# Attention halves without a loop, with part of the row sums added by DMA

**Profile.** How to read it: one execution, slowest core, us unless ns; L and a number is a source line. 1 busy time by engine, 2 the same in 40 slices (tenths; PEclk the granted TensorE clock), 3 DMA queues, 4 the chain that set the end, 5 groups by cost and what they waited for, 6 DMA issues and landing times. The chain is left out here.

```text
span 3268.6 us, 57485 instructions
## 1 busy us (share of the span) xinstructions
PE 3106.9 (95%) x16048; PEld 2007.7 (61%) x16048; DVE 2185.5 (67%) x3728; ACT 1555.7 (48%) x2955; POOL 1782.6 (55%) x1355
## 2 busy tenths in 40 slices
PE   6999999789999999999999999999984999999998
PEld 5888888545554555445455554454533888888887
DVE  4544454387777777777777777777724677777775
ACT  2222222146666666666566666666652334433442
POOL 0000000059988898889888988898972122222220
PEclk8999999879999999999999999999996999999999
DMA  5555555423231313131313132323203232233221
GB/s 182 206 205 205 193 205 179 155 70 102 67 92 58 100 56 101 56 102 56 101 56 102 56 93 65 96 62 88 70 12 102 77 103 83 71 103 103 78 76 52
DMA packets 212988, 330.23 MB, mean 101 GB/s; under 512 B 43137, under 2 KB 78025, under 8 KB 212873
## 3 DMA queue, kind: packets, MB, share of 16 engines
q1 hardware_dynamic: 212872, 329.07, 32.2%
HBM read 209.20 MB, written 118.10 MB: 100 GB/s over the span
## 5 line engine op out<-in xcount | busy, mean ns | idle before, releaser
L717 DVE TENSOR_REDUCE b_neg_part<-b_m 128x1 f32<-128x512 f32 x2048 | 1256.2, 679 | 455.3 <-PE b_m L608 455.1
L657 POOL TENSOR_TENSOR b_acc<-b_acc,b_prob 128x512 f32<-128x512 f32 x1024 | 1274.3, 1280 | 4.8 <-ACT b_prob L698 4.8
L698 ACT ACTIVATE b_prob<-b_score 128x512 f32<-128x512 f32 x2048 | 1049.0, 623 | 401.4 <-PE b_score L572 367.8
L572 PE MATMUL b_score<-b_q_stack,b_k_stack 99*128 99x512 f32 x2048 | 859.4, 421 | 37.1 <-ACT b_prob L698 30.6
L608 PE MATMUL b_m<-b_k_stack,b_q_stack 97*128 97x512 f32 x2048 | 839.0, 414 | 21.5 <-DMA b_k_stack<-mask_rows 21.3
L572 PEld LDWEIGHTS b_score<-b_q_stack,b_k_stack 99*128 99x128 f32 x2048 | 389.3, 190 | 422.7 <-issue 221.6
L584 PE MATMUL b_out<-b_prob,b_v_in 128*32 128x512 f32 x4096 | 514.6, 622 | 1.2 <-ACT b_prob L698 1.2
L608 PEld LDWEIGHTS b_m<-b_k_stack,b_q_stack 97*128 97x128 f32 x2048 | 397.5, 194 | 121.0 <-DVE b_neg_part L717 44.4
L657 POOL TENSOR_TENSOR b_acc<-b_prob 128x512 f32<-128x512 f32 x256 | 322.6, 1280 | 213.2 <-ACT b_prob L698 213.2
L271 POOL TENSOR_TENSOR a_rstd<-a_variance,a_power 128x4 f32<-128x4 f32 x16 | 16.2, 1011 | 520.4 <-DVE a_variance L321 520.4
L584 PEld LDWEIGHTS b_out<-b_prob,b_v_in 128*32 128x32 f32 x4096 | 109.5, 112 | 253.3 <-issue 183.3
(11 more groups left out here) (85 smaller groups left out, 2838.8 us busy)
## 6 DMA issues: line engine op xcount, KB each, us to landing
b_q_stack<-q_half SPq DMA_DIRECT2D x384, 128.0 KB
b_k_stack<-k_half SPq DMA_DIRECT2D x384, 128.0 KB
q_half<-a_q_out SPq DMA_DIRECT2D x32, 1024.0 KB, 6.1
k_half<-a_k_out SPq DMA_DIRECT2D x32, 1024.0 KB, 5.4
a_x_in<-in_x_dram SPq DMA_DIRECT2D x16, 1024.0 KB, 7.9
a_c_in<-in_ctx_dram SPq DMA_DIRECT2D x16, 1024.0 KB, 5.7
v_rows<-a_v_out SPq DMA_DIRECT2D x64, 256.0 KB, 2.9
b_v_in<-v_rows SPq DMA_DIRECT2D x32, 512.0 KB, 4.3
```

What stands on the lines that cost most here:

```text
L572: nc.tensor.matmul(place_bank(n, u)[:], k_stack[p][:, h, kc * P:(kc + 1) * P], q_stack[p][:, r % 2, h, :], start=True, stop=True).then_inc ...
L657: nc.gpsimd.tensor_tensor(total[:, h, :], prob[0][:, h, :] if kc == 1 else total[:, h, :], prob[kc][:, h, :], ALU.add).then_inc(pool_added, 1)
L698: nc.scalar.activation(prob[kc][:, h, :], place_bank(n, u)[:], ACT.Exp).then_inc(read_out, 1)
L717: nc.vector.tensor_reduce(neg_part[odd][:, j, col:col + 1], bank[:], mybir.AxisListType.X, ALU.max, negate=True).then_inc(m_free, 1)
```

**Starting point.**

| | before |
|---|---|
| median of 3 runs | 3282.38 us (3272.19 to 3283.9) |
| profiled execution | 3270.64 us, span 3268.6 us |
| TensorE matmuls busy | 3106.9 us (95%) |
| VectorE busy | 2185.5 us (67%) |
| GpSimd busy | 1782.6 us (55%) |
| ScalarE busy | 1555.7 us (48%) |
| attention window 1490 to 1990 us: TensorE, GpSimd, VectorE busy | 490.04, 453.60, 370.58 us |
| same window: granted TensorE clock, DMA share | 0.98, 0.27 |

**Reference program.**

```python
q = split_heads(layernorm(x) @ Wq.T); k = split_heads(ctx @ Wk.T); v = split_heads(ctx @ Wv.T)
scores = einsum('bhqd,bhkd->bhqk', q, k) / sqrt(32)
attn = softmax(where(mask, scores, -inf))
x = x + einsum('bhqk,bhkd->bhqd', attn, v).merged_heads @ Wo.T
xn = layernorm(x); prev = shifted_by_one_position(xn)
r = sigmoid((mu_r * xn + (1 - mu_r) * prev) @ W_r.T)
k = square(relu((mu_k * xn + (1 - mu_k) * prev) @ W_k.T))
out = x + r * (k @ W_v.T)
```

**Modification.** The 64 halves are written out in Python for every engine, in place of 4 + loop of 14 x 4 + 4. GpSimd now adds five chunks into `acc` (`ADDED = 5`); chunks 5 and 6 are added to it by two accumulating DMAs that GpSimd issues (`JOINED = 2`), and `make_sums` multiplies `acc` and the last chunk alone. Queries are loaded by half (`load_q`) and keys by head (`load_k`), each with semaphores of its own. The maxima run 14 tiles ahead in place of 20. The copy of the turned maxima moves from ScalarE to VectorE, and their combination is one reduction.

```diff
-        AHEAD = 20
-        SUM_STEP = 2
-        GATHER_AT = 5
-        BEFORE_SUMS = SUM_STEP * PER + GATHER_AT
-        ADDED = 6
+        LAG = 5
+        AHEAD = 14
+        GATHER_AT = 4
+        BEFORE_SUMS = U - 8 + GATHER_AT
+        ADDED = 5
+        JOINED = 2
...
-        def halves(eng, half):
-            for r in range(4):
-                half(0, r)
-            with eng.Fori(1, NH // 4 - 1) as i:
-                for r in range(4):
-                    half(i, r)
-            for r in range(4):
-                half(NH // 4 - 1, r)
...
+            def load_q(g, j):
+                p = g % 2
+                for row, s in enumerate((0, 0, 1)):
+                    sp.dma_start(q_stack[p][row * DH:(row + 1) * DH, j, :, :].bitcast(F32),
+                                 q_half[s][g, :, j * BLK:(j + 1) * BLK].rearrange("(h d) t -> d h t", h=HG)
+                                 ).then_inc(q_loaded[p][j], 16)
...
+            def half(n):
+                g = n // 2
+                if n > 0:
+                    sp.wait_ge(scored, place(n - 1, U - 1) + 1)
+                    if n % 2 == 1 and g + 2 < NG:
+                        load_q(g + 2, 0)
+                    if n % 2 == 0 and g + 1 < NG:
+                        for h in range(HG):
+                            load_k(g + 1, h)
+                        load_q(g + 1, 1)
...
-            def make_sums(n, odd):
-                pe.wait_ge(pool_added, (n + 1) * A)
+            def make_sums(n):
+                bank = score[sums_place(n) % RING]
+                pe.wait_ge(joined[JOINED - 1], (n + 1) * 16)
                 pe.wait_ge(read_out, sums_place(n) - (RING - 1))
-                parts = [acc[odd]] + prob[ADDED:]
+                parts = [acc[n % 2]] + prob[ADDED + JOINED:]
...
+            def join(n, s):
+                if s == 0:
+                    pool.wait_ge(pool_added, n * A + A)
+                else:
+                    pool.wait_ge(joined[s - 1], n * 16 + 16)
+                pool.wait_ge(read_out, place(n, (ADDED + s + 1) * HG - 1) + 1)
+                nc.gpsimd.dma_start(acc[n % 2][:], prob[ADDED + s][:], accum_op=ALU.add).then_inc(joined[s], 16)
+
+            for n in range(NH):
+                if n > 1:
                     pool.wait_ge(scored, sums_place(n - 2) + 1)
-                total = acc[r % 2]
+                total = acc[n % 2]
                 for kc in range(1, ADDED):
+                    if kc == 2 and n > 0:
+                        join(n - 1, 1)
                     for h in range(HG):
                         pool.wait_ge(read_out, place(n, kc * HG + h) + 1)
...
-            halves(pool, half)
+                join(n, 0)
+            join(NH - 1, 1)
...
                         if kc < ADDED:
-                            act.wait_ge(pool_added, n * A + (HG * max(kc, 1) - A))
+                            act.wait_ge(pool_added, (n - 1) * A + HG * max(kc, 1))
+                        elif kc < ADDED + JOINED:
+                            act.wait_ge(joined[kc - ADDED], n * 16)
...
-                    dve.wait_ge(max_high, n + (ahead + 1))
+                    if t > 0:
+                        dve.wait_ge(max_set, t * 32)
+                    nc.vector.tensor_copy(max_half[0][:], bank[0:COLS, 0:P]).then_inc(max_high, 1)
+                    dve.wait_ge(max_high, t + 1)
```

More of the change, by code:

```diff
@@ L385, in attend @@
         MRING = 4
-        AHEAD = 20
-        TURN = TILES - AHEAD + 5
-        ENTRIES = TILES + 1
-        PER = U // 4
-        GATHER_AT = 5
-        SUM_STEP = 2
-        BEFORE_SUMS = SUM_STEP * PER + GATHER_AT
-        PLACES = U + 1
-        ADDED = 6
+        LAG = 5
+        AHEAD = 14
+        BLOCKS = 4
+        PER = U // BLOCKS
+        CHUNKS = KC // BLOCKS
+        GATHER_AT = 4
+        BEFORE_SUMS = U - 8 + GATHER_AT
+        ADDED = 5
+        JOINED = 2
         A = HG * (ADDED - 1)
         RAW_AT = GATHER_AT + 1
-        COMBINE = TILES - AHEAD + 1
         INVERT = 6
-        LOADS = 7
         W = BLK // DH
@@ L406, in attend @@
         acc = [sb(f"acc{p}", [P, HG, BLK]) for p in range(2)]
-        neg_part = [sb(f"neg_part{p}", [P, NB, COLS]) for p in range(2)]
+        part_max = [sb(f"part_max{p}", [P, COLS, NB]) for p in range(2)]
         neg_max = sb("neg_max", [P, COLS])
@@ L420, in attend @@
         block_made = sem("block_made")
-        head_loaded = [[sem(f"head_loaded{p}_{h}") for h in range(HG)] for p in range(2)]
+        q_loaded = [[sem(f"q_loaded{p}_{j}") for j in range(NB)] for p in range(2)]
+        k_loaded = [[sem(f"k_loaded{p}_{h}") for h in range(HG)] for p in range(2)]
         v_loaded = [sem(f"v_loaded{p}") for p in range(2)]
@@ L431, in attend @@
         pool_added = sem("pool_added")
+        joined = [sem(f"joined{s}") for s in range(JOINED)]
         sums_moved = sem("sums_moved")
@@ L437, in attend @@
         block = ctx.enter_context(nc.Block())
-        def early(n, least):
-            return isinstance(n, int) and n < least
         def place(n, u):
-            return u if early(n, 1) else n * PLACES + (u - 1 + (u >= BEFORE_SUMS))
-        def place_bank(n, u):
-            return score[(u if early(n, 1) else u - 1 + (u >= BEFORE_SUMS)) % RING]
+            return n * U + max(n - 1, 0) + u + (n > 0 and u >= BEFORE_SUMS)
         def sums_place(n):
-            return (n + 1) * PLACES + (-1 if isinstance(n, int) and n == NH - 1 else BEFORE_SUMS - 1)
@@ L454, in sums_bank @@
[L454 to L473, removed]
-        def halves(eng, half):
-            for r in range(4):
-                half(0, r)
-            with eng.Fori(1, NH // 4 - 1) as i:
-                for r in range(4):
-                    half(i, r)
-            for r in range(4):
-                half(NH // 4 - 1, r)
+            return place(n + 1, BEFORE_SUMS) - 1 if n + 1 < NH else place(n, U - 1) + 1
@@ new lines, in attend @@
+        fills = []
+        for t in range(NH):
+            fills += [("tile", t, k) for k in range(LAG)] + ([("turn", t - 1, 0)] if t else [])
+            fills += [("tile", t, k) for k in range(LAG, TILES)]
+        fills.append(("turn", NH - 1, 0))
+        last_tile = [fills.index(("tile", t, TILES - 1)) for t in range(NH)]
+        turned = [fills.index(("turn", t, 0)) for t in range(NH)]
+        begin = [turned[0] + 1]
+        begin += [min(turned[n] + 1 + AHEAD - LAG, len(fills)) for n in range(1, NH)] + [len(fills)]
@@ L484, in _, with fills_at, load_k @@
+        def fills_at(n, u):
+            span = begin[n + 1] - begin[n]
+            return range(begin[n] + u * span // U, begin[n] + (u + 1) * span // U)
         @block.sync
         def _(sp):
-            def load_head(g, p, h):
-                done = head_loaded[p][h]
+            def load_q(g, j):
+                p = g % 2
                 for row, s in enumerate((0, 0, 1)):
-                    sp.dma_start(q_stack[p][row * DH:(row + 1) * DH, :, h, :].bitcast(F32),
-                                 q_half[s][g, h * DH:(h + 1) * DH, :].rearrange("d (j t) -> d j t", j=NB)
-                                 ).then_inc(done, 16)
+                    sp.dma_start(q_stack[p][row * DH:(row + 1) * DH, j, :, :].bitcast(F32),
+                                 q_half[s][g, :, j * BLK:(j + 1) * BLK].rearrange("(h d) t -> d h t", h=HG)
+                                 ).then_inc(q_loaded[p][j], 16)
+            def load_k(g, h):
+                p = g % 2
@@ L492, in load_head @@
                 for row, s in enumerate((0, 1, 0)):
                     sp.dma_start(k_stack[p][row * DH:(row + 1) * DH, h, :].bitcast(F32),
-                                 k_half[s][g, h * DH:(h + 1) * DH, :]).then_inc(done, 16)
+                                 k_half[s][g, h * DH:(h + 1) * DH, :]).then_inc(k_loaded[p][h], 16)
                 sp.dma_start(k_stack[p][STACK - 1:STACK, h, :].bitcast(F32), mask_rows[g].rearrange("(a k) -> a k", a=1)
-                             ).then_inc(done, 16)
@@ L498, in load_v, with set_maxima @@
[L498 to L503, removed]
+                             ).then_inc(k_loaded[p][h], 16)
+            def load_v(g):
+                sp.dma_start(v_in[g % 2][:], v_rows[g]).then_inc(v_loaded[g % 2], 16)
+            def set_maxima(t):
+                sp.wait_ge(m_free, turned[t] + 1)
                 for s in range(2):
-                    sp.dma_start(q_stack[p][STACK + s:STACK + s + 1, j, :, :].bitcast(F32),
+                    sp.dma_start(q_stack[t // 2 % 2][STACK + s:STACK + s + 1, t % 2, :, :].bitcast(F32),
@@ L506, in set_maxima, with store_raw @@
                                  max_half[s][:].bitcast(F32)).then_inc(max_set, 16)
-            def store_raw(n, g, r):
+            def store_raw(n):
                 sp.wait_ge(raw_made, n + 1)
-                j = r % 2
-                sp.dma_start(attended[g, :, j * BLK:(j + 1) * BLK], raw[j][:]).then_inc(stored[j], 16)
+                j = n % 2
```

(208 more changed lines are left out.)

**Effect.** Change in run time: +0.78%.

The changed kernel takes 3303.38 us (median of 18 runs, 3281.42 to 3313.72), the kernel before 3273.49 us (18 runs, 3268.29 to 3294.41). The ratio is 1.0078, 95% interval 1.006 to 1.0095: slower by 0.8%. A gain of 3.4% (3168 us) was forecast.

The account below looks back on a forecast made before the run. TensorE was taken to bound the attention stage: 3280 - 57 (loop) - 58 (sums) + 12 (last sums) = about 3177 us, less some 10 us for fewer tiles at the start, 3168 us; range 3125 to 3300.

Parts of the forecast that it names:

- TensorE bounds the stage: Attention stage: TensorE sets the time of its 64 halves, one half taking 26.42 us in steady state.
- Writing out the loop gives back 57 us: TensorE at the loop's turns: fourteen iterations of four halves each lose 4.1 us, which written-out code gives back.
- One part less in the sums gives 0.9 us a half: make_sums on TensorE: multiplying two parts instead of three saves 0.9 us a half, 58 us over 64 halves.
- The two DMAs form a chain through GpSimd: GpSimd: twelve additions (15.3 us), one landing and two issues of an estimated 1 us are the least a half takes.
- the forecast's 8 us: Accumulating DMA: the landing time allowed before GpSimd's chain passes TensorE's 25.5 us a half.
- the likeliest case: Whole kernel: the predicted 3168 us, faster than before, with chance 0.73 for faster.
- The strongest way to the other side: Accumulating DMA lands in 14 us, halves take about 31 us, 224 us more, some 3500 us; slower had chance 0.20.
- What a late landing costs: Attention halves: a 14 us landing makes each about 31 us long, 64 x (31 - 27.5) = 224 us more.
- The last sums cost 12 us more: End of the stage: the sums after the last half wait for two accumulating DMAs, perhaps 12 us.
- the shorter run of tiles before the first half gives some 10: Start of the stage: fewer tiles run before the first half, which saves some 10 us.

**Why the prediction was wrong.**

The main cause of the slower kernel is the second accumulating DMA of a half, which adds chunk 6 to `acc`: it is issued about 5 us after the half's first additions begin, has to land before ScalarE may overwrite chunk 6, 8.4 us later, and in every second half shares the DMA engines with a burst of key, query and value loads. In those halves it lands in 9.8 to 12.1 us, in all others in 6.9 to 7.9. In one such half it lands in 10.5 us, ScalarE waits 2.2 us, TensorE 2.0, and the half takes 29.7 us; in the next, without key loads, it lands in 6.9 us and the half takes 25.7. With this DMA left out and the first one and all loads kept, the kernel took 3216.2 us instead of 3303.4, although TensorE again multiplied a third part for the sums; with both left out it took 3214.8. With the same loads, but the queries and values moved behind that DMA, it took 3266.0; with the key loads left out 3244.0.

- *TensorE bounds the stage, and what is taken off its path counts.* Right. Without accumulating DMAs TensorE is busy 596.9 of 600 us and the halves take 26.5 to 26.7 us.
- *Writing out the loop gives back 57 us.* Nearly right. With the accumulating DMAs undone and all else of the change kept, the stage from the first half's first addition to the last half's takes 1679.9 us instead of 1735.3, 55 us less, 7 of them in half 0; the kernel is 2.1% faster. In halves 1 to 61, where the turns lie, it is 49 us: the turns, which cost 58 us beyond halves of 26.42 us, are gone, but each half now takes 26.56. This holds for the written-out halves together with the query loads, the 14 tiles and VectorE's copy, which weren't tried one by one. The Trainium skill, "Runtime: NRT & Kernel Launch", section "Instruction fetch mechanics", says that a taken branch to a page of instructions outside the two held ready has to wait until that page is fetched, and that this is one reason to write kernels out; the traces here agree in so far as the halves around the loop's turns took 27.4 to 30.0 us before and none there does written out, but no run shows the fetch itself.
- *One part less in the sums gives 0.9 us a half.* Right: undisturbed halves take 25.7 us with two parts and 26.5 with three.
- *The two DMAs form a chain through GpSimd (twelve additions, two issues and a landing), so that a landing may take 8 us; a plain load of 1 MB lands in 7.9.* Here the forecast failed, in the wait as well as in the landing. The chain is there (an issue takes 0.87 us against an estimated 1), but GpSimd waited on it only three times from 1000 to 2300 us, 1.5 us in all. The wait that makes halves long is one that the forecast doesn't have: ScalarE at chunk 6, held until the second DMA has landed, 57.0 us in 23 waits over the same stretch. ScalarE stands there 8.4 us after that DMA's issue, and that this is close to the forecast's 8 us is chance. The landing was taken from a plain load, 7.9 us, and that value, which just fits, went into the likeliest case. The median of all accumulating DMAs, 7.8 us, agrees with it, also by chance, and hides that in halves with key loads no second DMA landed in time. The text named the meeting with the key loads and gave it no term. It needed two kinds of halves: those with key loads, over the limit, and those without, under it. At 4.5 us for each of 30 long halves that term is about 135 us, more than the 102 us that the rest earned in the same stretch of halves 1 to 61.
- *The strongest way to the other side is a landing of 14 us in all halves, each then 31 us long, some 3500 us.* That a landing comes too late was the right fear. But the 31 us were the chain through GpSimd, and what came was 9.8 to 12.1 us in every second half, a wait of ScalarE, and 3303 us.
- *What a late landing costs.* The forecast charged it only as a longer chain. A wait of TensorE of 2.0 us made the half 4.0 us longer. In the gather behind the wait, from 1422.2 to 1425.5 us, the granted clock is 0.52, the lower of its two levels (1.2 of 2.4 GHz) nearly throughout, and the gather took 3.58 us instead of 1.92; behind a turn of the loop before, at a clock of 0.50, it took 3.64.
- *The last sums cost 12 us more; the shorter run of tiles before the first half gives some 10.* The end is 10.3 us longer. The first half's additions start only 1.6 us earlier, and half 0 is 6.8 us shorter, 8.4 in all; no run separates what the tiles have in it. Half 62 became 3.9 us longer, for which the forecast has no term.

The queue's side fits the Trainium skill, "DMA: Bandwidth & Descriptors", section "SWDGE vs HWDGE vs iDMA": GpSimd's DMAs and SyncE's go to different queues within each DMA engine, which serves them in turn. The trace agrees in so far as in the long half the two queues took 51.5% and 50.7% of the engines' time from 1405 to 1421 us, between them all of it. The fit that the Trainium skill, "DMA: Bandwidth & Descriptors", gives in section "Anatomy of one DMA — SWDGE (gpsimd) path", 2.0 us plus bytes over 436 GB/s, would be an estimated 4.4 us for 1 MB; the accumulating one measured 6.9 us at best.

What stays open: without the keys and with VectorE's reciprocal of the sums moved back, every second half still took 26.8 us on average and up to 29.1; queries and values were left in, and a kernel without any loads wasn't run. So it isn't shown that two chained accumulating DMAs would fit in all halves if nothing else moved, though the short halves of the changed kernel, 25.7 us each, speak for it.

**What to carry to other kernels.**

Price a DMA by its landing in the worst stretch, beside the transfers that run there, and against the time at which somebody needs it: a first accumulating DMA with 16.9 us to land (issued at 1417.36, its sums read at 1434.23 us) was free, while leaving out the second, with 8.4 us to land, saved 87 us of kernel time. Follow every wait on a transfer when you look for its limit, those of the engines that overwrite its source too: here the forecast had found only the one that hardly ever held. When a kernel works in pairs or groups, forecast each kind of iteration by itself; an average landing that just fits hides one that doesn't. And a short wait of TensorE may have to be charged with a slower clock behind it: here a wait of 2.0 us cost about as much again.

**What the runs showed of the hardware.**

An accumulating DMA of 1 MB within the core's memory has an issue record of 0.87 us on GpSimd (the next addition started 0.61 us after an issue, 1410.93 after 1410.32 us). It landed in 6.9 us at best and in up to 12.1 us beside loads. The moves of 2 KB that VectorE needs for the sums land in 1.8 us at the median, and in at most 2.4 in the kernel before from 1000 to 2300 us; with the accumulating DMAs and without the key loads some took up to 9.1 us, and VectorE waited for them up to 2.9 us, 63 us in 35 waits. Which of the transfers beside them held them up isn't shown. Moving only the reader of these moves ten tiles back was worth 35 us.
